# Selected output rows by a one-time membership table on VectorE instead of a one-hot matrix and sixteen matmuls

## The diff under test

The assignments are loaded once, at the beginning of the program, as 128x16 integers (one 4-byte element per output row, in the layout that `rsel` has). GpSimd turns them into a 128x16x64 float16 table `member`. The counts are summed by a matmul that leaves all 64 of them in every partition; `csel` is 128x64; VectorE multiplies the table by it and takes the maximum over the 64 clusters. The last dense chunk of the group goes ahead of the wait for `csel`, and the waits of TensorE for the one-hot matrix and for `rsel` are gone.

```diff
@@ buffers
-        onehot = R0[0:C, r0_rest + 4 * NK * C:r0_rest + 4 * NK * C + 2 * D].bitcast(F16)
+        member = R0[:, r0_rest:r0_rest + 2 * OT * C].bitcast(F16).rearrange("p (o c) -> p o c", c=C)
+        picked = R0[:, r0_rest + 2 * OT * C:r0_rest + 4 * OT * C].bitcast(F16).rearrange("p (o c) -> p o c", c=C)
-        asg_i, asg_f = RQ[0:C, 0:4 * G].bitcast(I32), RQ[0:C, 4 * G:8 * G].bitcast(F32)
-        asg_n = R0[0:C, r0_rest:r0_rest + 4 * G].bitcast(F32)
+        asg_i = sb("asg_i", [P, OT], I32)
+        asg_f = sb("asg_f", [P, OT], F32)
+        asg_n = sb("asg_n", [P, OT], F32)
-        csel = sb("csel", [C, 1], F16)
-        cidx = sb("cidx", [C, 1], F32)
-        cidx_i = sb("cidx_i", [C, 1], I32)
+        csel = sb("csel", [P, C], F16)
+        cidx = sb("cidx", [P, C], F32)
+        cidx_i = sb("cidx_i", [P, C], I32)
@@ SyncE, behind the load of the bias, near the start
+            sp.dma_start(asg_i[:, :], assign_b[0, :].rearrange("(o p) -> p o", p=P),
+                         allow_slow_non_contiguous=True).then_inc(asg_in, 16)
@@ GpSimd, constants
-            pool.iota(cidx_i[:, :], pattern=[[0, 1]], base=0, channel_multiplier=1).then_inc(consts, 1)
+            pool.iota(cidx_i[:, :], pattern=[[1, C]], base=0, channel_multiplier=0).then_inc(consts, 1)
@@ GpSimd, behind its last sums
-            for h in range(D // G):
-                part = slice(h * G, (h + 1) * G)
-                pool.dma_start(asg_i, assign_b[:, part]).then_inc(asg_in, 16)
-                pool.wait_ge(asg_in, 16 * (h + 1))
-                pool.tensor_copy(asg_f, asg_i).then_inc(onehot_step, 1)
-                pool.wait_ge(onehot_step, 5 * h + 1)
-                pool.tensor_scalar(asg_n, asg_f, 0.0, float(C), ALU.is_lt, ALU.mult).then_inc(onehot_step, 1)
-                pool.wait_ge(onehot_step, 5 * h + 2)
-                pool.tensor_tensor(asg_f, asg_f, asg_n, ALU.add).then_inc(onehot_step, 1)
-                pool.wait_ge(onehot_step, 5 * h + 3)
-                pool.tensor_scalar(asg_f, asg_f, 0.0, float(C - 1), ALU.max, ALU.min).then_inc(onehot_step, 1)
-                pool.wait_ge(onehot_step, 5 * h + 4)
-                pool.tensor_scalar(onehot[:, part], asg_f, cidx[:, 0:1], None, ALU.is_equal).then_inc(onehot_step, 1)
-                pool.wait_ge(onehot_step, 5 * h + 5)
+            pool.wait_ge(asg_in, 16)
+            pool.tensor_copy(asg_f[:, :], asg_i[:, :]).then_inc(member_step, 1)
+            pool.wait_ge(member_step, 1)
+            pool.tensor_scalar(asg_n[:, :], asg_f[:, :], 0.0, float(C), ALU.is_lt, ALU.mult).then_inc(member_step, 1)
+            pool.wait_ge(member_step, 2)
+            pool.tensor_tensor(asg_f[:, :], asg_f[:, :], asg_n[:, :], ALU.add).then_inc(member_step, 1)
+            pool.wait_ge(member_step, 3)
+            pool.tensor_scalar(asg_f[:, :], asg_f[:, :], 0.0, float(C - 1), ALU.max, ALU.min).then_inc(member_step, 1)
+            pool.wait_ge(member_step, 4)
+            for o in range(OT):
+                last = pool.tensor_scalar(member[:, o, :], cidx[:, :], asg_f[:, o:o + 1], None, ALU.is_equal)
+            last.then_inc(member_step, 1)
@@ VectorE, behind the hits of the second batch
-            dve.tensor_scalar(csel[:, :], ps[7][0:C, 0:1], 0.0, None, ALU.is_gt).then_inc(csel_ready, 1)
+            dve.tensor_scalar(csel[:, :], ps[7][:, 0:C], 0.0, None, ALU.is_gt).then_inc(csel_ready, 1)
             dve.wait_ge(misc_in, 16)
-            dve.wait_ge(rows_ready, 1)
-            dve.tensor_copy(rsel[:, 0, :], ps[7][:, 64:64 + OT]).then_inc(rsel_ready, 1)
+            dve.wait_ge(member_step, 5)
+            dve.wait_ge(csel_ready, 1)
+            dve.tensor_tensor(picked, member, csel[:, :].unsqueeze(1).to_broadcast([P, OT, C]), ALU.mult).then_inc(picked_ready, 1)
+            dve.wait_ge(picked_ready, 1)
+            dve.tensor_reduce(rsel[:, 0, :], picked, AX.X, ALU.max).then_inc(rsel_ready, 1)
...
-            dve.wait_ge(onehot_step, 5 * (D // G))
             dve.wait_ge(stats_in, 16)
@@ TensorE, behind the logits
             pe.wait_ge(hits_ready, 1)
-            pe.matmul(ps[7][0:C, 0:1], hall[:, :], ones16[:, 0:1], start=True, stop=True).then_inc(count_ready, 1)
+            pe.matmul(ps[7][:, 0:C], ones16[:, :], hall[:, :], start=True, stop=True).then_inc(count_ready, 1)
             dense_chunk(0, 3, NK - 2)
+            dense_chunk(0, 3, NK - 1).then_inc(dense_ready, 1)
             pe.wait_ge(csel_ready, 1)
-            pe.wait_ge(onehot_step, 5 * (D // G))
-            for o in range(OT):
-                last = pe.matmul(ps[7][:, 64 + o:65 + o], onehot[:, o * P:(o + 1) * P], csel[:, :], start=True, stop=True)
-            last.then_inc(rows_ready, 1)
-            dense_chunk(0, 3, NK - 1).then_inc(dense_ready, 1)
-            pe.wait_ge(rsel_ready, 1)
```

More of the change, by code:

```diff
@@ L183, in bass_xattn_ffn @@
             sem(n) for n in "cmax_ready call_ready cscale_step chi_ready clo_ready".split()]
[L184 to L187, removed]
+        (logit_ready, soft_step, shift_ready, exp_ready, hits_ready, count_ready, csel_ready, rsel_ready,
+         diag_ready, qb_ready, qbc_ready, member_step, picked_ready) = [sem(n) for n in (
+            "logit_ready soft_step shift_ready exp_ready hits_ready count_ready csel_ready rsel_ready "
+            "diag_ready qb_ready qbc_ready member_step picked_ready").split()]
         waited = sem("waited")
```

## What the kernel has to compute

```python
def _L0_ffn_ref(input, weight, bias, centroids, assignments):   # 2048 x 2048 weight, 64 clusters
    x = input.reshape(-1, shape[-1])                             # 2048 rows
    dots = jax.nn.softmax(x @ centroids.T / TEMPERATURE, axis=-1)
    hits = dots > THRESHOLD
    query_sel = jnp.any(hits, axis=1)
    cluster_sel = jnp.any(hits, axis=0)                          # 64 flags
    row_sel = cluster_sel[assignments]                           # 2048 flags, one per output row
    dense = x @ weight.T + bias
    out = jnp.where(query_sel[:, None] & row_sel[None, :], dense, 0)
```

## Baseline

| what | value |
|---|---|
| median of 3 runs | 1090.05 us (1088.63 to 1093.12) |
| profiled execution, span | 1087.0 us |
| TensorE matmul busy | 959.7 us (88%) |
| VectorE busy | 638.9 us (59%) |
| ScalarE busy | 340.4 us (31%) |
| GpSimd busy | 202.3 us (19%) |
| chain that ended last, by engine | TensorE 66%, VectorE 10%, GpSimd 9%, issue 8%, ScalarE 4%, DMA 3% |

### Profiler output for the unedited kernel

The page is one execution under the profiler, slowest core; times in us unless marked ns, Lnnn a source line. Parts: engine busy times, 40 slices in busy tenths (PEclk is TensorE's granted clock), DMA queues, the critical chain, the costliest instruction groups (busy, mean ns, idle before and its releaser), DMA issues.

```text
span 1087.0 us, 13955 instructions
## 1 busy us (share of the span) xinstructions
PE 959.7 (88%) x5076; PEld 452.8 (42%) x5076; DVE 638.9 (59%) x940; ACT 340.4 (31%) x332; POOL 202.3 (19%) x106
## 2 busy tenths in 40 slices
PE   1689998798868759718999999999999999999998
PEld 1344443333344325403444444444444444444443
DVE  7786663797994789517873453453443543543433
ACT  4767775877823235202211011011011011011000
POOL 0023332663342445860000000000000000000000
PEclk9899999899998869959999999999999999999999
DMA  7858863554621101201221021011011011010000
GB/s 302 311 204 277 288 226 137 195 198 152 210 78 39 39 0 7 83 10 39 87 88 58 29 68 58 29 58 68 29 58 68 29 58 50 36 68 29 19 29 29
DMA packets 30627, 104.32 MB, mean 96 GB/s; under 512 B 3584, under 2 KB 3584, under 8 KB 28416
## 3 DMA queue, kind: packets, MB, share of 16 engines
q1 hardware_dynamic: 30272, 103.31, 27.3%
q0 software_dynamic: 320, 0.54, 0.5%
HBM read 87.04 MB, written 16.79 MB: 96 GB/s over the span
## 4 chain that ended last, share of the span: by engine, by line
PE 66%; DVE 10%; POOL 9%; issue 8%; ACT 4%; DMA 3%; DVEq 0%; POOLq 0%; ACTq 0%; SPq 0%
PE ps L1314 18%; PE ps L1316 18%; PE ps L1315 18%; PE ps L1175 12%; POOL acc L407 3%; DVE XY L839 2%; POOL RQ L438 2%; DMA RQ<-in_assign_b 2%; DVE XY L793 1%; DVE RX L834 1%; DVE XY L775 1%; DVE bnst L727 1%; POOL R L440 1%; PE ps L1158 1%; ACT XY L478 1%
## 5 line engine op out<-in xcount | busy, mean ns | idle before, releaser
L1314 PE MATMUL ps<-XY,R 128*128 128x512 f16 x1024 | 392.1, 383 | 13.5 <-DVE R L966 11.6
L1315 PE MATMUL ps<-XY,R 128*128 128x512 f16 x1024 | 391.9, 383 | 0.0
L1316 PE MATMUL ps<-XY,R 128*128 128x512 f16 x1024 | 391.5, 382 | 0.0
L670 ACT ACTIVATE acc<-ps,rsel,osc 128x512 f32<-128x512 f32 x63 | 48.7, 777 | 498.5 <-PE ps L1316 432.7
L1109 DVE TENSOR_TENSOR acc<-acc,RQ 128x512 f32<-128x512 f32 x63 | 43.4, 689 | 241.3 <-ACT acc L670 241.3
L1314 PEld LDWEIGHTS ps<-XY,R 128*128 128x128 f16 x1024 | 101.1, 99 | 135.4 <-issue 9.3
L1316 PEld LDWEIGHTS ps<-XY,R 128*128 128x128 f16 x1024 | 101.0, 99 | 123.3 <-issue 4.5
L1315 PEld LDWEIGHTS ps<-XY,R 128*128 128x128 f16 x1024 | 100.9, 99 | 120.1 <-issue 3.9
L1175 PE MATMUL ps<-R,RQ 128*128 128x512 f16 x512 | 114.7, 383 | 21.8 <-ACT RQ L486 13.8
L363 POOL PARTITION_ALL_REDUCE wst<-wst x16 | 8.5, 531 | 490.7 <-DVE wst L962 467.5
L1175 PEld LDWEIGHTS ps<-R,RQ 128*128 128x128 f16 x512 | 49.6, 99 | 86.9 <-DVE XY L775 19.8
(11 more groups left out here) (157 smaller groups left out, 912.8 us busy)
## 6 DMA issues: line engine op xcount, KB each, us to landing
RC<-in_ctx_t SPq DMA_DIRECT2D x64, 512.0 KB, 4.3
XY<-in_x SPq DMA_DIRECT2D x16, 1024.0 KB, 7.5
XY<-in_xT SPq DMA_DIRECT2D x32, 512.0 KB, 5.5
out_t<-RQ SPq DMA_DIRECT2D x64, 256.0 KB, 2.1
RC<-in_w_t SPq DMA_DIRECT2D x8, 1024.0 KB, 5.0
R<-in_w_t SPq DMA_DIRECT2D x8, 1024.0 KB, 6.1
RX<-row_stats SPq DMA_DIRECT2D x1, 2048.0 KB, 7.4
RX<-in_cent_t SPq DMA_DIRECT2D x1, 512.0 KB, 4.1
```

Of the source, the lines that this page charges most:

```text
L670: act.activation(t_out[g % 2], ps[banks[s][g]][:, :], ACT.Identity, scale=osc[:, s, :], bias=bcol(o)).then_inc(masked_ready, 1)
L1314: pe.matmul(acc, w_hi[s][:, k, :], hi, start=(k == 0), stop=False)
L1315: pe.matmul(acc, w_hi[s][:, k, :], lo, start=False, stop=False)
L1316: return pe.matmul(acc, w_lo[s][:, k, :], hi, start=False, stop=(k == NK - 1))
```

## Forecast, written ahead of the run

The prediction took the one-hot matrix, which makes `rsel` late, to bound the kernel. From 1090 us it took 28 for earlier flags and 2 for issue time, added 3 for the early load: 1063 us, range 1054 to 1073.

## Timing with the edit

The kernel now needs 2.4% less time.

The kernel after the change takes 1063.81 us (median of 4 runs, 1063.50 to 1065.28) against 1089.78 us of the kernel before beside it (median of 4 runs, one more than in the table above): ratio 0.9761, 95% interval 0.9739 to 0.9783. It is 26.0 us faster. The profiled executions are 1061.7 and 1087.0 us long, a difference of 25.3 us.

A forecast was written before the change was run, and what follows sets the result against it.

The forecast's parts named there:

- The one-hot matrix bounds the kernel, and the table does not: Between `csel` (454.6) and the `rsel` copy (485.3): VectorE idles 30.7 us for the one-hot matrix; the table stands before `csel`.
- 28 from the earlier flags: Behind `csel`: `rsel` ready at 457.2 in place of 485.4, a gain of 28 us.
- The two VectorE passes: Behind `csel`, in place of the one-hot work: two passes over 128x1024 at 1.21 us each.
- How it bounds it: Ahead of the steady loop: the one-hot chain over GpSimd delays `rsel`; its work leaves the path, gaining 28 us.
- The table's time: GpSimd ahead of `csel`: sixteen compares of 0.3 us, 6 us with small steps; table at about 451 even if held.
- 2 us off the 5.69 us of issue time ahead of the GpSimd reduction: Ahead of TensorE's steady loop: some of the 5.69 us issue time may go as GpSimd is free earlier, 2 us.
- 3 us that the first batch loses to the early load of 2048 single elements: Early stage: the load takes about 23 us with x and context loads queued behind; 3 us not won back.

## Looking back

### Why the prediction was nearly right in its sum, and where its terms were off

The forecast was 1063 us, the measurement 1063.81 us. The terms:

- **The one-hot matrix bounds the kernel, and the table does not: right, and this is the main cause.** In the kernel before, GpSimd finished the four pieces of the one-hot matrix at 484.5 us, 30 us behind the moment when the selected clusters were known (454.6 us), and VectorE idled 30.7 us. With only the first of the four pieces made, and the sixteen matmuls and every wait of TensorE kept in place, the kernel took 1063.14 us, as fast as the change within the intervals. From the selected clusters to the steady dense loop the stretch fell from 48.1 to 19.5 us, 28.6 us; the forecast had 28 from the earlier flags and 2 from issue time. The two VectorE passes were counted at 1.21 us each; the multiplication took 0.69 and the maximum 1.22.
- **How it bounds it: half told.** The forecast followed only the row flags. GpSimd's program order is a second way: with the table in use and the old four pieces run behind it for nobody, the flags were ready at 459.8 us and the kernel still took 1090.42 us (one run), because the reduction for the third weight tile stood behind that work and ran at 494.2 in place of 468.6 us. The sum came out because the change removes the work and not only the wait for it.
- **The table's time: right in what it meant, wrong in how.** The forecast had compares of 0.3 us, from an eighth of the elements per instruction, that could be held until VectorE's stream ended, and the table at about 451. (An eighth holds per partition, 64 elements for 512; with twice the partitions it is a quarter of all elements.) They ran through the stream at 2.3 us each and were done at 444.4. With the table put behind the stream one compare took 0.44 us and the table stood at 456.3, still 0.8 us ahead of the flags of the clusters in that run.
- **2 us off the 5.69 us of issue time ahead of the GpSimd reduction, because GpSimd is free earlier: this step failed.** Nothing of this time, in which the engine waited for nothing that the profile shows, went: 5.76 us, with GpSimd free 18 us before VectorE's maximum that releases the reduction. A spare reduction right behind the table had 5.82 us of issue early, off the path, and the real one then came 0.2 us behind VectorE's maximum; with it the kernel took 1055.96 us, 0.966 of the kernel before, where the change alone has 0.976.
- **3 us that the first batch loses to the early load of 2048 single elements: this step failed too.** The load landed in 10.2 us, where 23 were worked out from a store of 1024 elements that went through GpSimd's queue and took 11.4. A nearer row of the kernel before was the load of the bias, 8.0 KB on the same queue just ahead of it, which landed in 9.8 us. The standard deviations of the first batch were sent off at 256.3 us, against 257.1 before: no delay is seen up to there.
- **Losses that the forecast did not have.** The stage ahead of the selected clusters grew by 0.9 us, part of it in VectorE's subtractions at 1.25 in place of 1.21 us; with the table behind the stream they took 1.21 us again. And TensorE's clock cost 1.5 us: it waited 7.40 us ahead of the loop where it had waited 3.2, and its next 7 matmuls followed each other at about 0.43 us, the lower of the two levels (1.2 GHz), before 0.22 us (2.4 GHz). A further 0.9 us was lost by the second batch's store at 406 us, a time that varies from 405.6 to 408.1 us among the kernels run, with and without the early load. The trace shows TensorE's clock there too: sixteen 128x512 matmuls behind the first batch's variance sums took 5.73 us where they took 3.61, at a granted clock of 0.64 instead of 1.00 (252.5 to 258.5 us); part of these 2.1 us was won back by 406. In the kernel with one piece of the one-hot matrix, which has no early load, the same matmuls took 5.30 us, so the load is not needed for it; what lowered the clock there stays open.

In the spans, then: 28.6 won, 0.9, 0.9 and 1.5 lost, 25.3 in all. The forecast had 30 won and 3 lost. The gain from the earlier flags was foreseen with its cause; that the rest came out so close is luck, as the 3 us forecast for the load were not lost there and 3.3 us were lost elsewhere.

### What to carry to other kernels

When an off-path engine makes something late, ask for everything that stands behind that work in its program order, not only for who waits for its result; a test is to run the work for nobody and see whether the gain survives. Work on GpSimd that goes beside a VectorE stream should be sized by its held duration, and one factor does not serve for all: here the 128x64 compare took five times its free time (2.34 for 0.44 us) and the 64x512 cast forty times (24.17 for 0.60 us). Where one GpSimd reduction opens a stage behind other GpSimd work, a spare one ahead of it, while nobody waits, takes its issue time off the path: here the time went from 1063.81 to 1055.96 us, beside the change's own 26.0 us.

### What the runs showed of the hardware that was not expected

A GpSimd reduction over partitions that came behind other GpSimd work had 5.7 to 6.3 us of issue time in every kernel run, and again each time other work had come between (5.67, 5.85 and 5.76 us in the kernel after; the first of a program came behind 8.4 to 9.3 us of idle time put down to issue). One that followed such a reduction directly came 0.2 us behind what released it. In the Trainium skill, "GPSIMD Engine Reference", section "Instruction dispatch", the first call to a freshly loaded kernel on this engine pays a load of its code of about 6 us. This trace agrees in size, with 5.76 us. That it is a load of code is not shown: in the 5.7 us ahead of that reduction (462.9 to 468.6 us) no packet moved on any DMA queue in the profile. And the time came back three times in the same program, not only at the first call.

A GpSimd compare of 128x64 took 0.44 us behind VectorE's stream and 2.34 us beside VectorE operations that have two inputs in SBUF, the on-chip memory; the 64x512 cast took 24.17 us beside them in the kernel before, and 0.60 us behind them. "GPSIMD Engine Reference" of the Trainium skill, section "Key points", says that GpSimd "Shares its SBUF interfaces with VectorE", with contention where VectorE's instruction has two inputs there; this trace agrees, and adds that VectorE lost only 0.04 us in each subtraction (1.25 for 1.21 us) and nothing in the operation between (1.21 us).

Ahead of the steady loop, TensorE's granted clock was at its lower level for the first 7 matmuls after a wait of 7.40 us in the kernel after and for the first 10 after one of 5.87 us in the kernel with one piece, and not at all after waits of 1.38 us (with the spare reduction) and 3.17 us (kernel before). The wait alone does not decide it: behind a wait of 1.72 us at about 250 us, the same in both kernels, the granted clock from 252.5 to 258.5 us was 0.64 in the kernel after and 1.00 in the kernel before.
